# Far products of an attention tile: three sets of columns on TensorE instead of a sum on GpSimd

## The edit

The loop in `far_values` that added the third product to the first is gone. `far_add` takes as many products as the tile has (one to three) and adds each as columns of its own, three matmuls a product. The waits on GpSimd's products count products alone, so `FARS` stands where `FARV` stood.

```diff
-FARV = [sum(len(far_of(u)) + (len(far_of(u)) == 3) for u in range(t)) for t in range(NTL + 1)]
...
                         pool.tensor_mul(tmp[:, j * VA_W + w0:j * VA_W + w0 + 4 * SLOT],
                                         vaug[:, v0 + w0:v0 + w0 + 4 * SLOT],
                                         view(sct, (t % TPC) * 48 + j * 16 + 4 * g, (1, 4), (0, SLOT))).then_inc(m_fv)
-                if len(offs) == 3:
-                    for g in range(4):
-                        w0 = g * 4 * SLOT
-                        pool.wait_ge(m_fv, 4 * FARV[t] + 9 + g)
-                        pool.tensor_add(tmp[:, w0:w0 + 4 * SLOT], tmp[:, w0:w0 + 4 * SLOT],
-                                        tmp[:, 2 * VA_W + w0:2 * VA_W + w0 + 4 * SLOT]).then_inc(m_fv)
...
             def far_add(t):
-                n = min(2, len(far_of(t)))
+                n = len(far_of(t))
                 if not n:
                     return
-                pe.wait_ge(m_fv, 4 * FARV[t + 1])
+                pe.wait_ge(m_fv, 4 * FARS[t + 1])
                 for j in range(n):
                     for b in range(3):
                         w = min(HPB, H - b * HPB) * SLOT
```

More of the change, by code:

```diff
@@ L622, in v_copy @@
                 act.wait_ge(m_v, 4 * c + j + 1)
-                if c and FARV[t - TPC]:
-                    act.wait_ge(m_fv, 4 * FARV[t - TPC])
+                if c and FARS[t - TPC]:
+                    act.wait_ge(m_fv, 4 * FARS[t - TPC])
                 if c and len(far_of(t - TPC)) == 3:
-                    act.wait_ge(m_fv, 4 * FARV[t - TPC] + 4)
+                    act.wait_ge(m_fv, 4 * FARS[t - TPC] + 4)
                 act.activation(view(vaug, vslot(t) + g * 8 * SLOT, (SLOT, 8), (1, 64)),
@@ L642, in far_exp @@
                 act.wait_ge(m_fs, FARS[t + 1])
-                if FARV[t - 1]:
-                    act.wait_ge(m_fv, 4 * FARV[t - 1])
+                if FARS[t - 1]:
+                    act.wait_ge(m_fv, 4 * FARS[t - 1])
                 act.activation(sct[:, i * 48:i * 48 + w], po[:, 1024 + FAR0 + i * 48:1024 + FAR0 + i * 48 + w],
```

## What the kernel has to compute

```python
# layer 0; x is 16 x 2048 x 1024, 16 heads of 64
n   = layernorm(x)
q, k, v = split(n @ W_qkv + b_qkv)
att = softmax(where(fenwick_mask, q @ k.T / 8, -inf))
x   = x + (att @ v) @ W_proj + b_proj
s   = layernorm(x) @ Win + bin_
h   = relu(s[..., None] * W1 + b1)            # 16 inner values for each of 64
g   = einsum('btmh,mh->btm', h, W2) + b2
x   = x + g @ Wout + bout
```

## Where the time went without the edit

| | before |
|---|---|
| median of 3 runs | 727.44 us (726.96 to 727.49) |
| the profiled execution: its time, its span | 723.79 us, 722.2 us |
| TensorE busy | 639.0 us, 88% |
| VectorE busy | 513.1 us, 71% |
| ScalarE busy | 378.2 us, 52% |
| GpSimd busy | 340.7 us, 47% |
| GpSimd products, L355 | 272, 177.0 us, 685 ns each |
| GpSimd additions of the third product, L362 | 64, 54.8 us, 885 ns each |
| TensorE busy from 300 to 340 us | 38.11 of 40 us |
| TensorE's idle time just before the far columns, L879 | none listed |

### Its profile

How to read it: one execution, slowest core, us unless ns; L and a number is a source line. 1 busy time by engine, 2 the same in 40 slices (tenths; PEclk the granted TensorE clock), 3 DMA queues, 4 the chain that set the end, 5 groups by cost and what they waited for, 6 DMA issues and landing times.

```text
span 722.2 us, 17673 instructions; the slowest of 8 cores (719.9 to 722.2 us)
## 1 busy us (share of the span) xinstructions
PE 639.0 (88%) x5598; PEld 448.1 (62%) x5660; DVE 513.1 (71%) x868; ACT 378.2 (52%) x873; POOL 340.7 (47%) x477
## 2 busy tenths in 40 slices
PE   1699679999999999998999999999999999998574
PEld 0584356676767676675766676676757676675342
DVE  4310677777787878888776767776777978877764
ACT  2344335656565554656464664656564654656262
POOL 3000192524266685758581131624255785756740
PEclk9999799999999999999999999999999999999786
DMA  8999341342534243254524342342445163220321
GB/s 180 165 163 151 120 59 32 57 136 44 147 60 131 47 100 107 44 146 46 146 50 129 74 126 66 77 114 49 143 60 147 31 107 99 61 74 17 102 73 74
DMA packets 110504, 67.82 MB, mean 94 GB/s; under 512 B 97679, under 2 KB 97807, under 8 KB 110416
## 3 DMA queue, kind: packets, MB, share of 16 engines
q1 hardware_dynamic: 104688, 57.71, 33.2%
q0 software_dynamic: 5728, 8.98, 8.5%
HBM read 35.29 MB, written 16.78 MB: 72 GB/s over the span
## 4 chain that ended last, share of the span: by engine, by line
PE 55%; DVE 23%; issue 11%; ACT 7%; DMA 3%; DVEq 1%; ACTq 0%; SPq 0%
PE p_job L797 21%; PE p_job L888 10%; PE p_job L813 8%; PE p_sc L828 5%; DVE s_obuf L438 4%; DVE s_bs L382 4%; PE p_o L848 3%; ACT s_pm L635 3%; DVE s_pm L428 2%; DVE s_x L447 2%; DVE s_ebuf L420 2%; DVE s_qZ L407 2%; DMA s_xT<-s_xn 2%; DVE s_bs L450 2%; ACT s_kT L616 2%
## 5 line engine op out<-in xcount | busy, mean ns | idle before, releaser
L355 POOL TENSOR_TENSOR s_tmp<-s_vaug,s_sct 128x264 bf16<-128x264 bf16 x272 | 177.0, 685 | 194.5 <-PE p_o L879 194.5
L797 PE MATMUL p_job<-s_xT,s_wqkv 128*128 128x256 bf16 x2048 | 245.0, 275 | 8.2 <-ACT s_qT L608 4.9
L428 DVE TENSOR_TENSOR s_pm<-s_pm,s_mask 128x512 bf16<-128x512 bf16 (+1 forms) x256 | 145.8, 570 | 121.1 <-ACT s_pm L635 118.6
L797 PEld LDWEIGHTS p_job<-s_xT,s_wqkv 128*128 128x128 bf16 x2048 | 195.7, 98 | 36.0 <-issue 12.2
L635 ACT ACTIVATE s_pm<-p_sc 128x512 bf16<-128x512 f32 (+1 forms) x256 | 148.1, 581 | 68.6 <-PE p_o L848 51.3
L342 POOL TENSOR_TENSOR s_x<-s_x,s_bpb 128x256 f32<-128x256 f32 x128 | 102.6, 835 | 156.9 <-DVE s_bpb L531 78.9
L813 PE MATMUL p_job<-s_wqkv,s_xT 128*128 128x512 bf16 x483 | 114.4, 379 | 1.5
L888 PE MATMUL p_job<-s_wproj,s_oT 128*128 128x512 bf16 x465 | 110.6, 379 | 3.1 <-DVE s_pm L428 0.8
L848 PE MATMUL p_o<-s_vaug,s_pm 128*128 128x66 bf16 x992 | 73.1, 195 | 30.4 <-DVE s_obuf L438 24.7
L828 PE MATMUL p_sc<-s_qZ,s_kT 128*128 128x256 bf16 x496 | 97.8, 278 | 2.0 <-ACT s_pm L635 1.9
L608 ACT ACTIVATE s_qT<-p_job,s_col 128x256 bf16<-128x256 f32 x128 | 53.6, 471 | 79.3 <-PE p_job L797 57.3
(11 more groups left out here) (80 smaller groups left out, 500.4 us busy)
## 6 DMA issues: line engine op xcount, KB each, us to landing
s_x<-x SPq DMA_DIRECT2D x32, 512.0 KB, 4.5
y<-s_x SPq DMA_DIRECT2D x31, 512.0 KB, 3.0
s_wqkv<-wqkv POOLq DMA_DIRECT2D x3, 2048.0 KB, 35.0
s_wproj<-wproj POOLq DMA_DIRECT2D x1, 2048.0 KB, 62.9
s_xT<-s_xn SPq DMA_TRANSPOSE x59, 3.1
s_bpb<-bproj SPq DMA_DIRECT2D x1, 512.0 KB, 10.0
y<-s_x SPq DMA_DIRECT2D x2, 256.0 KB, 2.2
s_oT<-s_obuf SPq DMA_TRANSPOSE x31, 3.1
```

The source lines that it names most:

```text
L355: pool.tensor_mul(tmp[:, j * VA_W + w0:j * VA_W + w0 + 4 * SLOT], vaug[:, v0 + w0:v0 + w0 + 4 * SLOT], view(sct, (t % TPC) * 48 + j * 16 + ...
L428: dve.tensor_tensor(pm[:, p0:p0 + w], pm[:, p0:p0 + w], mask[:, 0:w], OP.min).then_inc(m_mask)
L797: t = pe.matmul(b[:, k * CH:(k + 1) * CH], wqkv[:, w:w + 128], xT[:, x0:x0 + CH], start=(k == 0 and d == 0), stop=(k == 1 and d == NDC - 1))
```

## Timing with the edit

Change in run time: -0.84%.

| | before | after |
|---|---|---|
| median | 727.47 us of 4 runs (726.96 to 729.43) | 721.53 us of 4 runs (720.63 to 723.17) |
| ratio | | 0.9916, 95% interval 0.9890 to 0.9942 |
| profiled execution: its time, span of the slowest core | 723.79 us, 722.2 us | 723.17 us, 721.6 us |
| median span of the two dies | 721.4 and 721.5 us | 716.2 and 718.4 us |
| GpSimd busy | 340.7 us | 283.8 us |

The account below looks back on a forecast made before the run. The prediction took TensorE to set the pace in the sixteen tiles with three far products. 727.4 us plus 7.0 for added columns minus 1.5 for a less slowed VectorE gave 732.9; it predicted 732.8 us, range 729.0 to 735.8.

Parts of the forecast that it names:

- a way to a faster kernel: Strongest opposing case: less disturbed VectorE ends TensorE's waits, 12 us against 7 us added, giving 722.5 us; faster: chance 0.13.
- the sum 727.4 + 7.0 - 1.5: Forecast total, 732.9 us: starting time, plus added far columns in sixteen tiles, minus credit for a less slowed VectorE.
- The credit of 1.5 us: Estimated gain from VectorE's mask and far query-key products being less slowed by GpSimd, as TensorE rarely waits for VectorE.
- The 7.0 us of columns: Three added matmuls per three-far-product tile, 1,056 columns at 0.42 ns, cost 0.44 us each, 7.0 us over sixteen tiles.
- Nothing hides them: Added columns paid in full: VectorE's normalisation waits for them, TensorE's next value matmul for that; 7.0 us in sixteen tiles.

## Review

### Why the prediction was wrong

The forecast was slower, 732.8 us (729.0 to 735.8); the kernel took 721.53 us. The prediction had also named a way to a faster kernel, at 722.5 us, and gave 0.13 to any faster time: a less disturbed VectorE would end TensorE's waits for the normalised output and for the query copies, 12 us against 7 us of columns. It came close in the number, in part by luck: it too paid for the columns in full, and it let VectorE's relief end waits of which the columns ended a part.

**The main cause** is that GpSimd's additions, which read SBUF, slowed VectorE, that TensorE waited for VectorE, and that the added columns ran almost wholly in time in which TensorE had stood idle. With the three sets of columns kept and the four additions put back, into a tile that nobody reads, the kernel took 726.5 us, 0.9990 of the kernel before; with writes of zeros in their place, about four fifths as long, it took 720.38 us. In the eight tiles of the first sequence that have three far products the additions are worth 163.4 - 158.9 = 4.5 us.

**Two terms of the sum 727.4 + 7.0 - 1.5 failed.** The credit of 1.5 us for a less disturbed VectorE measured about 6 us, beside three sets of columns (726.5 us with the additions, 720.38 us with writes). The 7.0 us of columns, taken as paid in full, measured -2.7 to +1.2 us beside the additions (that ratio's 95% interval, 0.9963 to 1.0016).

**"I credit 1.5 us"** was mis-sized. The rows were right: VectorE's mask took 636 ns where GpSimd worked much and 526 ns where it worked less, and its far query-key product 1018 and 686 ns. After the change, in the same stretch, they took 535 and 747 ns. But the credit was then cut down by comparing TensorE's waits with those of the lighter stretch, where VectorE was fast and the waits were no smaller. That comparison proves nothing: the tiles of the lighter stretch have no additions in the kernel before either, and their waits stand unchanged, for a cause that was not looked into. Core 2, 400 to 545 us, before and after:

```profile
PE p_o L848 <- DVE s_obuf L438: 4.6, 6, 1.4
```

```profile
PE p_o L841 <- DVE s_obuf L431: 4.6, 6, 1.4
```

In the heavier stretch, 230 to 400 us on core 3, the waits for the query copies (2.5 us before) were gone once the additions were, with two sets of columns as with three. Those for the normalised output, 3.8 us before, were still 3.5 us with two sets and 0.3 us with three. The bound that stood in the profile, the 8.63 us of 200 that TensorE idled in the heavier tiles, was the better guide: 8.3 us of it went.

**"Nothing hides them"**, the step on the 7.0 us of added columns, was right in size and wrong in effect. The columns did add 7.2 us of TensorE time. But the argument took `far_add` for the last thing that `o_norm` waits for. In the timeline of before, the far columns began at 319.61 us and took 1.06 us, and the reciprocal of `o_norm` began at 323.19 us, some 2.5 us after their end: VectorE was still at the mask and at other work of its queue. So the columns ran while TensorE would have waited. With the additions put back, the third set lengthened eight tiles by 0.3 us instead of 3.6 us, and TensorE's idle time in 200 us fell from 8.63 to 5.07 us.

**What the prediction did not see at all** is that the far columns also set when GpSimd begins its next products. With two sets GpSimd began 0.15 us ahead of VectorE's mask, which took 0.76 us; with three sets 0.31 us behind it, and the mask took 0.43 us. Holding GpSimd back until that mask in every second tile, with two sets and the third product left out, shortened the eight tiles from 159.9 to 158.6 us (one run, all eight cores alike). Without that, two sets and no additions were slower in these tiles than three sets (159.9 against 158.9 us). For the whole kernel this is not shown: the median of a run's eight cores is 716.0 us with two sets and 717.8 us with three.

**How far the sum closes.** Taking away the additions with two sets left cut TensorE's idle time in 200 us by 8.63 - 4.17 = 4.46 us, and adding the set with the additions left by 8.63 - 5.07 = 3.56 us; together 8.0 of the 8.3 us that the change took away. In time, the eight tiles fell by 3.2 us for the additions alone (163.1 to 159.9), rose by 0.3 us for the set alone (to 163.4), and fell by 4.2 us for both; the 1.3 us more is of the size that GpSimd's later start gave.

The whole kernel gained about 6 us (4.2 to 8.0 by the interval), of which those eight tiles of the first sequence show 4.2 us. `o_norm` begins with a reciprocal, one for each of a core's 32 tiles. In the second sequence the chunks from the 24th to the 28th reciprocal gained 1.6 and 1.2 us (medians of the cores: 41.5 to 39.9 and 41.2 to 40.1 us), but the last chunk lost again: from the 29th reciprocal to the 30th it took 22.6 instead of 21.7 us in every kernel with three sets, additions or not, so there the columns seem to be paid. From the 16th reciprocal to the 24th, in tiles with fewer far products, the median core took 159.9 us before and 160.5 us after, and from the 24th to the 32nd 150.8 and 150.7 us, so nothing is left there of the gain. A part of the 6 us lies in how far the slowest core falls behind: the median of a run's eight cores went from 721.5 us (the profiled execution) to 717.8 us (median of four runs), 3.7 us. What makes up the rest was not settled: the cores of one run differ at the end by more than the effect.

The Trainium skill, "SBUF — State Buffer", section "Who interferes with whom", states that a VectorE instruction with two SBUF inputs contends with a GpSimd instruction that reads SBUF, and not with one that only writes it. The trace agrees, with 1014 ns for the far query-key product in the kernel with the additions and 747 ns in the one with writes. The Trainium skill, same page, section "SBUF: two separate sides", says that whichever of the two starts first keeps the shared pair of ports for its whole instruction and the other waits. The mask behind GpSimd by 0.15 us (0.76 us) and ahead of it by 0.31 us (0.43 us) agrees with the order, but not with a full wait: a product takes some 0.67 us, so 0.52 us of it were left, and the mask lost 0.33 us.

### What to carry to other kernels

Work on GpSimd that nobody waits for can still set the time, if it reads SBUF while VectorE's operations with two SBUF inputs run and the bound engine waits for VectorE; price it by what it does to VectorE's mean durations, and by the bound engine's idle time in that stage. Before extra work on the bound engine is added in full, look at when the engine that follows really begins: if it is late for a reason of its own, the work lies in the wait. And a semaphore that ends one wait also starts another engine; 0.45 us later can be the better time.

### What the runs showed of the hardware

- GpSimd's zero writes (336 columns, 396 ns each) left VectorE's mask and far products at 539 and 747 ns, where additions (264 columns, 909 ns) held them at 616 and 1014 ns. Two far products wholly under additions took 2.26 us, and 1.29 us under writes. VectorE's residual sum, which takes one input from PSUM, took 680 ns beside much GpSimd work and 682 ns after the change (core 2, 240 to 360 us).
- A mask that GpSimd's products preceded by 0.15 us took 0.76 us, and one that preceded them by 0.31 us took 0.43 us. Holding GpSimd back there, in every second tile, was worth 1.3 us in eight tiles (one run).
- 3.6 us of added TensorE work in eight tiles cost 0.3 us beside the additions, where TensorE had idle time; the next 3.6 us, without the additions and with no idle time left, cost 1.7 us (one run).
